# Graph attention layer: splitting the output weight inside the dense rows' loop, and a new order of small loads

## The diff under test

The bias is loaded by SyncE ahead of the flags. ScalarE's load of all records waits until flags and unit records are there. The links' maximum with the flag comes ahead of the first products. The eight high parts of the output weight are made by ScalarE inside the loop, behind its exponential, and the eight low parts by VectorE at the end of the loop, ahead of TensorE's totals, which wait for them. Behind the loop, VectorE makes the mask first, and the bias pair comes behind the first scores.

```diff
@@ SyncE
+            sp.dma_start(b_in[:, :], b_out.partition_broadcast(2)).then_inc(bias_in, 16)
             with sp.Fori(0, count) as u:
                 sp.dma_start(of_row[:, :], rec_d[bass.ds(first_row(u), UNIT), R_SELF:R_SELF + 2].rearrange("i (o c) -> i o c", o=1
...
@@ VectorE
-            def w_low(first, last):
-                for k in range(first, last):
-                    dve.wait_ge(w_high, k + 1)
+            def w_low(u):
+                for k in range(KT):
+                    dve.wait_ge(w_high, u * KT + (k + 1))
                     dve.scalar_tensor_tensor(w_lo[:, k, :], stage[:, k, :], W_LIFT, w_hi[:, k, :],
                                              ALU.mult, ALU.subtract).then_inc(w_split, 1)
...
                 dve.sem_inc(carried, 1)
-                unit_parts(u, 0)
                 dve.wait_ge(uadj_in, (u + 1) * 16)
                 dve.tensor_scalar(uadj[:, :], uadj[:, :], of_row[:, 1:2], None, ALU.max).then_inc(lone_fixed, 1)
+                unit_parts(u, 0)
                 dve.wait_ge(turned, u + 1)
...
                                       ).then_inc(sum_ready, 1)
+                w_low(u)
                 dve.wait_ge(totalled, u + 1)
                 dve.reciprocal(recip[:, :], total_ps[:, :])
...
-            w_low(0, KT)
-            dve.wait_ge(const_made, 5)
-            dve.tensor_scalar(minus[:, :], identf[:, :], -1.0 / H_LIFT, None, ALU.mult).then_inc(mask_made, 1)
-            dve.tensor_copy(second[:, :], second_i[:, :])
             dve.wait_ge(rec_in, 16)
             dve.tensor_scalar(masked[:, :, :], rec[:, :, 0:SLOTS].bitcast(U32), float(2 * N), MASKED,
                               ALU.is_ge, ALU.mult).then_inc(mask_made, 1)
+            dve.wait_ge(const_made, 5)
+            dve.tensor_scalar(minus[:, :], identf[:, :], -1.0 / H_LIFT, None, ALU.mult).then_inc(mask_made, 1)
+            dve.tensor_copy(second[:, :], second_i[:, :]).then_inc(mask_made, 1)
             dve.wait_ge(bias_high, 1)
             dve.tensor_scalar(b_in[:, :], b_in[:, :], B_LIFT, None, ALU.mult).then_inc(mask_made, 1)
-            dve.wait_ge(mask_made, 3)
-            dve.scalar_tensor_tensor(b_pair[:, :], b_high[:, :], second[:, 0:1], b_in[:, :],
-                                     ALU.mult, ALU.add).then_inc(bias_made, 1)
+            dve.wait_ge(mask_made, 4)
             offsets(0)
             scores(0)
             offsets(1)
+            dve.scalar_tensor_tensor(b_pair[:, :], b_high[:, :], second[:, 0:1], b_in[:, :],
+                                     ALU.mult, ALU.add).then_inc(bias_made, 1)
             weights(0)
@@ TensorE
                 pe.sem_inc(carried, 1)
+                pe.wait_ge(w_split, (u + 1) * KT)
+                pe.sem_inc(carried, 1)
                 for h in range(HEADS):
                     mm = pe.matmul(total_ps[:, h:h + 1], part_sum[:, h, :], ones[:, 0:1], start=True, stop=True)
                 mm.then_inc(totalled, 1)
-            pe.wait_ge(w_split, KT)
@@ ScalarE
+            act.wait_ge(of_row_in, 16)
+            act.wait_ge(urec_in, 16)
             act.dma_start(rec[:, :, :], rec_d.rearrange("(t p) r -> p t r", p=P)).then_inc(rec_in, 16)
-            act.dma_start(b_in[:, :], b_out.partition_broadcast(2)).then_inc(bias_in, 16)
-            for k in range(2):
-                act.activation(w_hi[:, k, :], stage[:, k, :], ACT.Copy, scale=W_LIFT).then_inc(w_high, 1)
             with act.Fori(0, count) as u:
                 act.wait_ge(expo_ready, u + 1)
                 act.activation(scale[:, :, :], expo[:, :, :], ACT.Exp).then_inc(scale_ready, 1)
+                for k in range(KT):
+                    act.activation(w_hi[:, k, :], stage[:, k, :], ACT.Copy, scale=W_LIFT).then_inc(w_high, 1)
...
-            for k in range(2, KT):
-                act.activation(w_hi[:, k, :], stage[:, k, :], ACT.Copy, scale=W_LIFT).then_inc(w_high, 1)
             for r in range(UNCLEARED, RING):
                 clear(r)
```

## The computation

```python
seq = (x @ W_seq).reshape(N, H, DH)            # N 4096, 16 heads of 64
score1 = jnp.einsum('nhd,d->hn', seq, a1)
score2 = jnp.einsum('nhd,d->hn', seq, a2)
scores = leaky_relu(score1[:, :, None] + score2[:, None, :], 0.2)
scores = scores + (1.0 - adj)[None, :, :] * -65500.0
attn = softmax(scores, axis=-1)                # adj: each link with probability 0.00195
hidden = jnp.einsum('hij,jhd->ihd', attn, seq).reshape(N, D_IN)
hidden = elu(hidden @ W_out + b_out)
out = layernorm(x + hidden, axis=-1)           # all float32
```

## Where the time went without the edit

| | |
|---|---|
| profiled execution, own time | 1174.08 us |
| its span in the profile | 1172.3 us |
| busy over the span | PE 87%, VectorE 76%, GpSimd 67%, ScalarE 33% |
| all records' load (ScalarE's queue) | issued 436.41, 7.9 us to landing |
| flags' load, unit records' load (SyncE's queue) | 6.0 and 7.0 us to landing |
| adjacency gather of the unit | 6.7 us to landing |
| scatter of the unit's rows | 10.7 us to landing |
| VectorE, end of the last sum over weights | 505.6 us |
| GpSimd, end of the memsets before its loop | 440.9 us |
| PE busy, 460 to 500 us, and 516 to 531 us | 40.00 of 40; 0.19 of 15 |
| granted TensorE clock, 445 to 460 us, 480 to 516 us | 0.50, 1.00 |

### Its profile

One profiled execution on the slowest core, in us unless ns is written; L12 is line 12 of the kernel. 1 busy time (PEld: TensorE's weight loads), 2 busy tenths in 40 slices (PEclk: granted clock), 3 DMA queues, 4 the chain that ended last, 5 costly groups with the idle time before them and its releaser, 6 DMA issues. The chain is left out here.

```text
span 1172.3 us, 16837 instructions
## 1 busy us (share of the span) xinstructions
PE 1022.4 (87%) x6544; PEld 677.2 (58%) x6544; DVE 889.3 (76%) x1308; ACT 388.9 (33%) x461; POOL 785.5 (67%) x510
## 2 busy tenths in 40 slices
PE   4999998999997915962999999999999999988970
PEld 2466665666664604961555555666666666656630
DVE  6977766687769306965879999999999999887701
ACT  5155645665552100030223323332322222111231
POOL 7839969999991560037646787877888878863113
PEclk9999999999998966985899999999999999989995
DMA  8448997988899919928978999999999999994114
GB/s 348 156 160 318 348 419 262 356 330 314 327 342 308 323 63 259 292 58 287 358 211 226 271 287 294 338 294 316 321 309 312 321 343 352 336 292 148 37 39 141
DMA packets 117348, 316.94 MB, mean 270 GB/s; under 512 B 11127, under 2 KB 61303, under 8 KB 113172
## 3 DMA queue, kind: packets, MB, share of 16 engines
q0 software_dynamic: 49376, 171.59, 45.4%
q1 hardware_dynamic: 57056, 109.39, 28.9%
q10 hardware_dynamic: 10836, 34.88, 7.9%
HBM read 271.52 MB, written 51.97 MB: 276 GB/s over the span
## 5 line engine op out<-in xcount | busy, mean ns | idle before, releaser
L931 POOL DMA_INDIRECT near<-seq_scratch,rec x271 | 305.8, 1128 | 120.9 <-issue 74.0
L1015 DVE TENSOR_TENSOR near<-near,weight_ps 128x1024 f32<-128x1024 f32 x271 | 317.4, 1214 | 1.1
L253 POOL TENSOR_TENSOR adj_in<-adj_in,number 128x4096 f32<-128x4096 f32 x32 | 283.1, 8902 | 31.3 <-DMA adj_in<-in_adj_dram 31.2
L1167 PE MATMUL accT<-identf,near 128*128 128x128 f32 x1760 | 235.4, 279 | 44.9 <-DVE near L1015 44.8
L1167 PEld LDWEIGHTS accT<-identf,near 128*128 128x128 f32 x1760 | 212.2, 144 | 88.8 <-issue 29.0
L529 PE MATMUL seq_ps<-w_hi,xT_hi 128*128 128x352 f16 (+1 forms) x736 | 230.5, 322 | 7.6 <-DVE w_lo L329 7.3
L529 PE MATMUL seq_ps<-w_lo,xT_hi 128*128 128x352 f16 (+1 forms) x736 | 230.1, 321 | 0.0
L1198 PE MATMUL z_ps<-w_out_hi,hT_hi 128*128 128x512 f16 x512 | 194.7, 380 | 0.0
L1198 PE MATMUL z_ps<-w_out_lo,hT_hi 128*128 128x512 f16 x512 | 194.0, 379 | 0.0
L356 DVE MAX8 cand<-adj_in 128x8 f32<-128x1024 f32 x128 | 147.3, 1213 | 20.2 <-POOL adj_in L253 19.5
L532 PE MATMUL seq_ps<-w_hi,xT_lo 128*128 128x352 f16 (+1 forms) x736 | 157.3, 321 | 0.0
(11 more groups left out here) (190 smaller groups left out, 1103.8 us busy)
## 6 DMA issues: line engine op xcount, KB each, us to landing
adj_in<-in_adj_dram SPq DMA_DIRECT2D x32, 2048.0 KB, 9.8
seq_scratch<-blank SPq DMA_DIRECT2D x32, 520.0 KB, 11.9
xin<-in_x_dram ACTq DMA_DIRECT2D x32, 512.0 KB, 9.7
near<-seq_scratch SPq DMA_DIRECT2D x8, 2048.0 KB, 11.4
seq_scratch<-seq ACTq DMA_DIRECT2D x28, 520.0 KB, 8.8
near<-seq_scratch,rec POOLq DMA_INDIRECT x271, 6.4
stage<-in_L_gnn_W_seq_dram SPq DMA_DIRECT2D x8, 512.0 KB, 10.9
stage<-in_L_gnn_W_out_dram SPq DMA_DIRECT2D x1, 4096.0 KB, 25.7
```

Of the source, the lines that this page charges most:

```text
L253: pool.tensor_tensor(adj_in[:, t % ADJS, :], adj_in[:, t % ADJS, :], number[:, :], ALU.mult).then_inc(is_numbered, 1)
L931: pool.indirect_dma_start(near[:, n % RING, :], None, seq_d, bass.IndirectOffsetOnAxis(ap=rec[:, TILES[i], s:s + 1].bitcast(U32), axis=0), ...
L1015: dve.tensor_tensor(rows, rows, weight[:, i % 2, s, :].rearrange("p (h o) -> p h o", o=1).broadcast_to([P, HEADS, DH]), ALU.mult).then_inc ...
L1167: mm = pe.matmul(accT[:, par, c, :], near[:, ring(i, u[0]), c * P:(c + 1) * P], identf[:, :], start=(j == 0 and c % 4 == 0), stop=(j == le ...
```

## On the chip

The kernel now needs 0.66% less time.

The changed kernel took 1166.15 us (median of six runs, 1164.0 to 1166.88); the kernel before, run beside it, 1174.11 us (1170.54 to 1175.7). The ratio is 0.9934, with a 95% interval of 0.9916 to 0.9951: faster, by 8.0 us between the medians. The profiled execution took 1166.88 us, its span is 1165.2 us.

A forecast was written before the change was run, and what follows sets the result against it. Behind the stage VectorE and TensorE run nearly full to the end, so a shift of the first gather should arrive unshortened. 1173.4 - 7.7 (scatter) - 1.8 (earlier loads) = 1163.9 us, range 1160.5 to 1168.0.

The forecast's parts named there:

- The main cause: End of the dense rows' loop: GpSimd's scatter, held by VectorE's eight splits, falls from 9.06 to about 1.1 us; minus 7.7 us.
- The splits fit into the idle time: Dense rows' loop: 9.15 us of splits fit almost without cost where VectorE waits 10.61 us for TensorE's sums.
- the second term: Start of the stage: flags loaded ahead of the records bring the adjacency gather sooner; counted 2 us, put at minus 1.8.
- The part in front of the adjacency gather: Start of the stage: flags come two to three us earlier, less half for the bias; GpSimd's memsets limit this to 2 us.
- this competition: Start of the stage: the records' load now competes with the adjacency gather; named beside the minus 1.8 us, without its own size.
- gains nothing by itself: Start of the stage: putting the links' maximum before the first products gains nothing, since VectorE needs both.
- The bias pair: Before the first weights: 1.27 us moved there, absorbed by VectorE's 2.39 us wait for gathers before the second scores.
- the first term: End of the dense rows' loop: GpSimd's scatter shortened by moving VectorE's eight splits; minus 7.7 us.

## Looking back

### Why the prediction was right, and where a term was off

Forecast were 1163.9 us and a range of 1160.5 to 1168.0; measured were 1166.15, from 1174.11 in the same comparison. "From the stage's start" below counts from GpSimd's first operation of the second stage.

**The main cause** is the one that was forecast. Before the change GpSimd's scatter of the 16 finished rows ran beside VectorE's eight splits of the output weight and took 9.06 us; the first neighbour gather, and with it everything behind, had to wait for its landing. With the splits inside the loop it takes 1.10 us. Moving the splits alone gave 1164.05 us beside 1172.21, ratio 0.994; the whole change without the low splits' move gave 1172.25 us, ratio 0.9993. The term was put at 7.7 us and measured 7.96 in the trace. It could be read from the trace of before: an instruction of a kind that takes about 1.1 us elsewhere lasted until 0.92 us behind the end of the splits. That GpSimd was held by VectorE's second input from SBUF was shown by feeding the same eight operations from PSUM: they still took 9.12 us and the scatter took 0.90. The Trainium skill says the same ("SBUF — State Buffer", "Who interferes with whom"): a VectorE instruction with two inputs in SBUF contends with a GpSimd instruction that reads SBUF. The traces agree, with the scatter at 9.06 us beside two inputs in SBUF and at 0.90 beside one. The same section reports a probe in which `tensor_tensor` did not stall a DMA, and infers that descriptor generation needs only the write side. Here a TENSOR_TENSOR addition of two tiles in SBUF stretched a neighbour gather from 0.99 to 1.96 us, and the measurement decides.

**The splits fit into the idle time**, as forecast. VectorE had waited 10.61 us for TensorE's totals; 9.16 us of splits left 1.34 us of waiting, and TensorE did not wait.

**The step that was mis-sized** is the second term, the earlier loads and the new order at the start of the stage, put at 1.8 us. The first multiplication by the adjacency came only 0.4 us sooner (18.59 us from the stage's start against 18.95), and the scatter 0.5 us sooner. The part in front of the adjacency gather held: the flags took 2.0 us to landing instead of 6.0, and since GpSimd's memsets then set the time, the gather went out 1.8 us sooner (5.60 us from the stage's start instead of 7.40). Two things behind it took most of that.

First, the gather took 8.1 us to land instead of 6.7, since the load of all records, which had gone in front of everything, now ran beside it. With that load held back until the gather had landed, the gather took 6.4 us and the first neighbour gather came 1.4 us sooner. The prediction named this competition and set no price on it; it cost 1.4 to 1.7 us.

Second, the new order on VectorE has a price, where the prediction said only that it "gains nothing by itself". Before the change the adjacency had landed at about 450.5 us (443.82 + 6.7), and VectorE took it up 2.2 us later without a wait, straight behind the products that it had begun in the meantime. Timeline of the kernel before:

```profile
452.70 0.48 DVE L1088 TENSOR_SCALAR near<-near,of_row 128x512 f32<-128x512 f32 x1
...
455.37 1.23 DVE L1101 TENSOR_TENSOR near<-near 128x1024 f32<-128x1024 f32 x1 [0.22 <-DVE near L1090]
```

From this maximum with the flag to the multiplication it took 2.67 us. After the change VectorE idles 5.22 us for the adjacency and does the 3.6 us of products only then, and from the maximum to the multiplication it takes 4.83 us (449.61 to 454.44). With the products in the idle time, the multiplication would come at about 16.4 us from the stage's start (13.76 + 2.67), 2.5 us sooner than before the change and not 0.4. This is an estimate from these rows: no run has the earlier loads with the old order. The prices of the two do not simply add up, since before the change it was the products and not the gather that came last in front of the multiplication.

**The bias pair**, now in front of the first weights, was to be absorbed by VectorE's wait of 2.39 us, and nearly was: 1.67 us of waiting are left before the second scores. What was not foreseen is that it reads two inputs from SBUF too, and so stretched one neighbour gather from 0.99 to 1.72 us. The second scores came 0.5 us later behind the first gather than before (16.22 us against 15.73). How much of that is the pair's is open: with the splits alone moved and the pair in its old place it was 15.96.

**The sum.** At the first gather the change had gained 8.5 us, at the third scores 8.0 (110.58 us from the stage's start against 118.59), and the medians are 8.0 us apart. That they agree so closely is partly luck. The stretch from the first gather to the end varies between executions by more than the second term: 639.4 us with the splits alone moved, 641.8 before, 643.8 after. So terms of half a microsecond can be read in the stage's trace but not in the whole time. Of the 2.3 us between forecast and measured time, 0.7 are the kernel before, which took 1174.11 us and not 1173.41; the second term explains 1.3 and the later second scores 0.5, less the 0.3 us by which the first term was too small.

### What to carry to other kernels

Look for an instruction of GpSimd that is several times as long as others of its kind and ends about a microsecond behind a run of VectorE operations: it is being held, and the path behind it gains when the VectorE work moves into an idle stretch of VectorE in which GpSimd has nothing to do, or reads one input from PSUM. When a small load is put ahead of a large one, ask what the large one will now run beside; here it held back the next transfer by 1.4 us. When an engine waits for data, leave in front of the wait what it can do without them; here the new order moved 3.6 us of products behind it. Count from a mark at the start of the stage when two traces are compared, since the stages in front vary by microseconds.

### What the runs showed of the hardware that was not expected

A run of eight VectorE operations back to back held GpSimd until the last had ended and did not let it in between two of them: the scatter, started 1.0 us into the run, ended 0.92 us behind the eighth. With the mask right behind the splits, in the kernel that had only the splits put back, it ended 0.91 us behind the mask, an operation with one tensor input (526.96 + 0.54, and 518.88 + 9.53). This points to that form holding GpSimd too; it was not tried apart.

Single operations do it as well. Timeline of the kernel before, three products with one input in PSUM and two gathers that start while they run, then an addition of two float32 tiles in SBUF and a gather that starts beside it:

```profile
547.38 3.48 DVE L1015 TENSOR_TENSOR near<-near,weight_ps 128x1024 f32<-128x1024 f32 x3
547.40 0.99 POOL L931 DMA_INDIRECT near<-seq_scratch,rec  x1 [0.30 <-issue]
548.70 0.99 POOL L931 DMA_INDIRECT near<-seq_scratch,rec  x1 [0.30 <-issue]
...
567.29 1.21 DVE L1021 TENSOR_TENSOR near<-near 128x1024 f32<-128x1024 f32 x1
567.41 1.96 POOL L931 DMA_INDIRECT near<-seq_scratch,rec  x1 [0.30 <-issue]
```

The gathers beside the products take 0.99 us each; the one beside the addition takes 1.96 us and ends 0.87 us behind it. It matters which starts first: in the same trace a gather that started at 558.34 us, 0.11 us ahead of such an addition at 558.45, took 0.99 us.

A DMA issue on ScalarE's queue did not wait for the eight activations in front of it: with the records' load written behind them it went out at 437.06 us, while they ran from 437.11 to 444.8. With a wait on a semaphore in front of it, it went out at 448.75 us.
